# Local attention scores of a tile: from two halves of four heads to one run of own scores and one of edge scores

### Which function is being tuned?

```python
def local_attn(x, Wqkv, Wout):            # W = 64, H = 8, DH = 64
    qkv = x @ Wqkv.T
    q, k, v = map(towin, jnp.split(qkv, 3, axis=-1))
    ke, ve = (expand(k), expand(v))       # each window with the one before and the one behind
    sim = jnp.einsum('bhnid,bhnjd->bhnij', q, ke) * SCALE
    sim = jnp.where(valid[None, None, :, None, :], sim, -1000000000.0)
    attn = jax.nn.softmax(sim, axis=-1)
    o = jnp.einsum('bhnij,bhnjd->bhnid', attn, ve)
    return o @ Wout.T

def route(x, routing_token, num_tokens):
    s = jnp.einsum('bnd,rd->brn', x, routing_token).reshape(x.shape[0], x.shape[1])
    def body(ab, _):                      # 50 iterations
        a = EPS * (logk - jax.nn.logsumexp((s + bb) / EPS, axis=-1, keepdims=True))
        bb = -jax.nn.relu(s + a)
    ...
    sel_scores, sel_idx = jax.lax.top_k(scores, num_tokens)

# the whole, on x of 4 x 1024 x 256
x = x + tanh(g_xattn) * cross_attention(layernorm(x), ctx_768)
y = layernorm(x)
light = local_attn(_ln(y, ln_w, ln_b), Wqkv, Wout_l)
sq, iq = route(y, rt_q, 128); skv, ikv = route(y, rt_kv, 256)
heavy = heavy_attn(y[iq], y[ikv], skv, ...) * sq
x = x + tanh(g_ffn) * (null_q, with heavy at iq, + light)
```

### What does the change do?

The own scores of all 8 heads are made in one run, then the edge scores of heads 0 to 3, then those of heads 4 to 7; the semaphore that tells VectorE of a finished half is raised twice, as before, behind each half's edges. The routing pass that stood between the halves comes behind all scores. The waits for PSUM banks stand before the own scores of each half.

```diff
--- before.py
+++ after.py
@@ -1190,22 +1190,24 @@
                                 ins = pe.matmul(found_ps[:, 2 * r:2 * r + 2], hot[:, r % 2, t], tk[:, r, t], start=(t == 0), stop=(t == TB - 1))
                             ins.then_inc(found, 1)
 
-                def score(t, g):
-                    if t >= 1:
-                        pe.wait_ge(exp_made, 2 * (b * TB + t) - 1 + g)
-                    both = [(2 * g + i, j, slice(DH * j, DH * (j + 1))) for i in range(2) for j in range(2)]
-                    for p, j, rows in both:
+                def score(t):
+                    heads = [(p, j, slice(DH * j, DH * (j + 1))) for p in range(HP) for j in range(2)]
+                    for p, j, rows in heads:
+                        if t >= 1 and j == 0 and p % 2 == 0:
+
+                            pe.wait_ge(exp_made, 2 * (b * TB + t) - 1 + p // 2)
                         pe.matmul(head_bank(2 * p + j)[:, OWN[j]], QT[rows, p, P * t:P * (t + 1)],
                                   KT[rows, p, P * t:P * (t + 1)], start=True, stop=True)
-                    for w, near in enumerate((2 * t - 1, 2 * t + 2)):
-                        for p, j, rows in both:
-                            out = head_bank(2 * p + j)[W * w:W * (w + 1), SIDE[j]]
-                            if 0 <= near < 2 * TB:
-                                ins = pe.matmul(out, QT[rows, p, P * t + W * w:P * t + W * (w + 1)],
-                                                KT[rows, p, W * near:W * (near + 1)], start=True, stop=True)
-                            else:
-                                ins = pe.matmul(out, ones[rows], masked[rows], start=True, stop=True)
-                    ins.then_inc(scored, 1)
+                    for g in range(2):
+                        for w, near in enumerate((2 * t - 1, 2 * t + 2)):
+                            for p, j, rows in heads[4 * g:4 * g + 4]:
+                                out = head_bank(2 * p + j)[W * w:W * (w + 1), SIDE[j]]
+                                if 0 <= near < 2 * TB:
+                                    ins = pe.matmul(out, QT[rows, p, P * t + W * w:P * t + W * (w + 1)],
+                                                    KT[rows, p, W * near:W * (near + 1)], start=True, stop=True)
+                                else:
+                                    ins = pe.matmul(out, ones[rows], masked[rows], start=True, stop=True)
+                        ins.then_inc(scored, 1)
 
                 pe.wait_ge(ylo_made, b * TB + HB)
                 for n in range(GH):
@@ -1218,9 +1220,8 @@
                 for t in range(TB + 3):
                     u, v = t - 2, t - 3
                     if t < TB:
-                        score(t, 0)
+                        score(t)
                         slot(t, 0)
-                        score(t, 1)
                     if t < 2:
                         for n in fills(t):
                             project(n)
```

### What did one profiled run look like?

One profiled execution on the slowest core, in us unless ns is written; L12 is line 12 of the kernel. 1 busy time (PEld: TensorE's weight loads), 2 busy tenths in 40 slices (PEclk: granted clock), 3 DMA queues, 4 the chain that ended last, 5 costly groups with the idle time before them and its releaser, 6 DMA issues. The chain is left out here.

```text
span 972.0 us, 20438 instructions
## 1 busy us (share of the span) xinstructions
PE 862.3 (89%) x7222; PEld 731.1 (75%) x7222; DVE 513.7 (53%) x1454; ACT 541.0 (56%) x2125; POOL 257.3 (26%) x208
## 2 busy tenths in 40 slices
PE   4889989998999993898999989998998999698985
PEld 3689978997998982676887778776887678566644
DVE  2557757767766666434453344535766645434422
ACT  2678767857876872456554564554553466343312
POOL 3023313313322333013230224202440146431000
PEclk9999999999999997799999989999999999899976
DMA  9500100000000012000010001100010032100000
GB/s 267 175 26 25 41 16 22 33 33 11 32 33 12 33 34 71 1 1 12 24 45 12 1 12 34 45 1 1 29 39 23 1 115 66 61 23 6 5 6 5
DMA packets 31684, 34.89 MB, mean 36 GB/s; under 512 B 4145, under 2 KB 29809, under 8 KB 31601
## 3 DMA queue, kind: packets, MB, share of 16 engines
q1 hardware_dynamic: 29920, 30.80, 9.8%
q0 software_dynamic: 960, 2.62, 0.9%
q10 hardware_dynamic: 720, 0.39, 0.2%
HBM read 16.50 MB, written 13.11 MB: 30 GB/s over the span
## 5 line engine op out<-in xcount | busy, mean ns | idle before, releaser
L276 ACT ACTIVATE cross_probs<-psum,cross_mx 128x77 f32<-128x77 f32 x512 | 159.1, 360 | 57.4 <-DVE cross_mx L355 57.2
L711 POOL TENSOR_TENSOR window_E<-window_E,window_wrc 128x768 f32<-128x768 f32 x64 | 92.6, 1466 | 274.5 <-DVE window_wrc L1076 267.6
L779 ACT ACTIVATE window_E<-psum,window_wmx 128x192 f32<-128x192 f32 x256 | 104.8, 435 | 80.5 <-DVE window_wmx L1026 80.5
L202 POOL TENSOR_TENSOR cross_probs<-cross_probs,cross_rc 128x1232 f32<-128x1232 f32 x32 | 72.3, 2261 | 231.1 <-DVE cross_rc L396 231.1
L276 ACT ACTIVATION_READ_ACCUMULATOR cross_probs<-psum,cross_mx 128x1 f32 x512 | 124.0, 242 | 0.0
L510 PE MATMUL psum<-cross_Uhi,cross_pThi 128*128 128x256 f32 x320 | 93.2, 291 | 7.8 <-DVE cross_pTlo L363 7.8
L510 PE MATMUL psum<-cross_Uhi,cross_pTlo 128*128 128x256 f32 x320 | 90.5, 283 | 0.0
L510 PE MATMUL psum<-cross_Ulo,cross_pThi 128*128 128x256 f32 x320 | 90.5, 283 | 0.0
L1168 PE MATMUL psum<-window_ysplit,window_Whi 128*128 128x512 f32 x256 | 78.9, 414 | 5.0 <-DVE window_ysplit L852 2.6
L510 PEld LDWEIGHTS psum<-cross_Uhi,cross_pThi 128*128 128x128 f32 x320 | 60.9, 190 | 9.5 <-issue 6.7
L1026 DVE TENSOR_REDUCE window_wmx<-psum 128x4 f32<-128x768 f32 x64 | 59.6, 955 | 15.7 <-PE psum L1204 14.0
(11 more groups left out here) (248 smaller groups left out, 2025.2 us busy)
## 6 DMA issues: line engine op xcount, KB each, us to landing
all_XR<-x SPq DMA_DIRECT2D x4, 1024.0 KB, 12.8
x_rows<-cross_x1b SPq DMA_DIRECT2D x32, 128.0 KB, 1.7
all_XR<-cross_x1b SPq DMA_DIRECT2D x32, 128.0 KB, 2.0
z_rows<-all_XR SPq DMA_DIRECT2D x32, 128.0 KB, 1.7
out<-window_outb SPq DMA_DIRECT2D x32, 128.0 KB, 1.7
window_Wst<-WqkvT SPq DMA_DIRECT2D x1, 1536.0 KB, 6.4
cross_WqT<-xWqT SPq DMA_DIRECT2D x1, 1024.0 KB, 17.7
cross_Wo<-xWo SPq DMA_DIRECT2D x1, 1024.0 KB, 12.2
```

The lines of the kernel that those rows point to most:

```text
L202: pool.tensor_tensor(pr, pr, cols(rc[:, t % 2], M), ALU.mult).then_inc(probs_made, 1)
L276: ins = act.activation(probs[:, t % 4, at], banks_s[j][:, M * hd - c0:M * (hd + 1) - c0], ACT.Exp, bias=mx[:, t % 2, hd:hd + 1], accum_out ...
L711: pool.tensor_tensor(e, e, cols(rc[:, t % 2, 4 * g:4 * g + 4], 3 * W), ALU.mult).then_inc(probs_made, 1)
L779: ins = act.activation(E[:, t % 3, h], head_bank(h), ACT.Exp, bias=mx[:, t % 2, h:h + 1], accum_out=sm[:, t % 2, h:h + 1])
```

### How fast was the old version?

| | |
|---|---|
| time, median of 3 runs | 979.1 us (975.36 to 988.06) |
| the profiled execution: time, span | 973.83 us, 972.0 us |
| granted TensorE clock, mean | 0.957 of full |
| TensorE busy | 862.3 us (89%) |
| TensorE weight loads busy | 731.1 us (75%) |
| ScalarE busy | 541.0 us (56%) |
| VectorE busy | 513.7 us (53%) |
| GpSimd busy | 257.3 us (26%) |
| 410 to 840 us (about the windowed stage): span, TensorE busy | 430.00 us, 401.17 us |

### Faster or slower?

Run time went up by 0.77%.

The changed kernel takes 989.0 us (median of 20 runs, 977.6 to 992.3) against 979.1 us before (median of 20, 973.7 to 989.3). The ratio is 1.0077, 95% interval 1.0047 to 1.0106: slower by 0.8%, about 7.5 us (4.6 to 10.4).

A forecast was written before the change was run, and what follows sets the result against it. The prediction took TensorE to set the pace, with a serial chain behind the late pass lengthening some tiles: 12 x 0.6 = 7 us lost, 20 x 0.2 = 4 us less, a rest of +3 us, so 982 us, range 974 to 991.

The forecast's parts named there:

- within 2%: Whole kernel: the outcome class of a time within 2% of before, given a chance of 0.92.
- the +3 of the sum: Windowed stage: 7 us lost in 12 tiles and 4 us less in the other 20, a rest of +3 us.
- The late pass delays VectorE's maxima: Behind the scores: VectorE's routing sum waits for the moved pass before the maxima, about 0.85 us later.
- The saving per change of tile shape: TensorE's scores: joining halves saves one change each way, about 0.2 us a tile, 6 us over 32 if TensorE stays the limit.
- Twelve tiles that each lose 0.6 us: First two batches, six of each eight tiles: chain grows by 0.85 us, gives back 0.2; 12 x 0.6 = 7 us lost.
- the margin: Before the edge transposes: about 0.2 us from the end of the first probability copies to the transposes' start.
- The other 20 tiles, taken to gain 0.2 us each: Tiles with projections between and the third batch keep 0.2 us; last batch's gain is eaten; 20 x 0.2 = 4 us less.
- The way to 970 us: Whole stage: shape change costs about 0.35 us, chain margin exceeds 0.2 us, TensorE stays the limit; no separate chance given.

### Why the sum of the prediction was near and its cause was not

The prediction was 982 us, 3 us over the 979 us of before, with a range of 974 to 991 that held the measured 989.0. The direction and "within 2%" held. The measured loss, 7.5 us (4.6 to 10.4) by the ratio 1.0077, is more than double the +3 of the sum, and most of it came from something that the sum did not have. That the range held is in that part luck.

**The main cause: half clock behind a longer wait.** In tile 2 of the first two batches (tiles counted from 0) TensorE's wait for the edge transposes, the four small transposes that need ScalarE's copies, grew from 1.30 to 2.45 us, and its granted clock fell from 2.4 to 1.2 GHz for 10.2 us at each wait. The tile went from 8.22 to 11.73 us. With the wait filled by 12 unused transposes, the data got ready no sooner, but the clock stayed full, the tile took 8.90 us, and the kernel was level with before (ratio 0.9993, 0.9945 to 1.0040). With that tile's scores in the old order and all else changed, the ratio was 0.9974 (0.9927 to 1.0021). In a fit of the times of seven kernels (before, the change and five variants of it, 112 runs) over the granted clock of each run, a microsecond at half clock cost 0.40 us. The change has 16.5 us more of it than before (122 against 105.5), by that slope 6.6 us of time (5.8 to 8.2 by the slopes of single kernels, 0.35 to 0.50), and at equal half-clock time the two kernels are 0.9 us (error 0.4) apart, the change ahead. Within these errors the measured loss is the clock. The long wait alone does not always bring it: with only the routing pass moved, the same wait of 2.45 us left the clock full in the first batch and halved it in the second, in two traces. The Trainium skill, "TensorE: Matmul & The Clock Gate", Part 1, says that the gate sets the clock by how busy TensorE has been; the trace agrees, with 1.00 granted behind the filled wait and 0.51 behind the open one. The Trainium skill, "TensorE: Matmul & The Clock Gate", Terms, prices throttled time at one less the granted share, here a half; the fit over these runs gives 0.40, and that decides here.

**The late pass delays VectorE's maxima: held.** The prediction had 0.85 us, the trace has 0.72 (1.68 to 2.40 us behind the first own score). In VectorE's program the routing sum that needs the pass stands ahead of the maxima, and they wait with it. With the sum put between the maxima of the two halves, steady tiles took 8.19 us instead of 8.91, and the kernel 0.9922 (0.9879 to 0.9964) of before.

**The saving per change of tile shape: held in kind, too small.** Estimated at 0.2 us a tile from the gaps between weight loads, it is 0.33 us (2.10 us for two halves, 1.77 for the joined runs). The Trainium skill, "TensorEngine Tiling (Array Packing)", Key Properties, says that a change of tiling mode drains TensorE; 0.33 us for fewer such changes fit that, though no run here shows a drain by itself. Joining alone, with the pass kept early, took 0.9995 (0.9956 to 1.0033) of before.

**Twelve tiles that each lose 0.6 us: this step failed.** It read one steady tile and took it for all six of a batch that have transposes behind the scores. Tiles 5 and 6 of the first two batches grew by 0.34 to 0.42 us, tiles 3 and 4 became 0.3 to 1.4 us shorter, and tile 2 grew by 3.51. In the steady tile that was read, the margin was mis-sized as well. The prediction took it to the weight load of the edge transposes, 0.2 us, but their matmuls started 0.21 us after that load, behind TensorE's other work. An estimate of that margin: with the change the transposes start 0.66 us after ScalarE's copies begin (493.61 to 494.27 us), so before they could have started at 483.84 us (the copies began at 483.18), and started at 484.13, a margin of 0.29 us. The delay of 0.72 less 0.29 is 0.43 us, and they start 0.44 us later. The steady tile's wait is short because eight matmuls of the output projection stand ahead of it; tile 2 has none, and its wait of 1.30 us was there to be read before. The prediction spoke of a margin of 0.2 us there too, and of no clock.

**The other 20 tiles, taken to gain 0.2 us each: in part.** Tiles 0 and 1 of the first two batches gained 0.42 to 0.43 us each. In the third batch steady tiles did not change (8.17 us), so the 0.2 us predicted for them wasn't there; TensorE now waits 0.16 us at the edge transposes. Its first three became 0.79, 0.33 and 0.83 us shorter, part of it because a half-clock stretch of 3.4 us stood there before. In the last batch half 0 was ready 0.45 us later, as predicted (0.4), but the steady tiles grew by 0.20 to 0.28 us, where a gain that is just eaten was predicted: TensorE now waits 0.32 to 0.39 us there. The 18 of these tiles that can be read (the last tile of a batch reaches beyond it) are 2.2 us shorter together, against 4 predicted for 20.

**The way to 970 us.** The prediction named it: a saving of 0.35 us a tile and a chain with more margin. The saving came, 0.33 us, but the margin of about 0.29 us did not cover the 0.72 us of delay, and TensorE waited.

**What the time alone could not show.** With only the pass moved, and the halves kept, the windowed stage took 437 us (429.5 before) and steady tiles 9.24 us, yet the ratio was 0.9972 (0.9923 to 1.0021). The runs of this kernel had 87 us at half clock against 105.5; at equal clock the edit costs 6.0 us (error 0.5).

**Left open.** The last stage, the same code everywhere, had 34 us at half clock in the trace of before and 58 us in that of the change, and took 124.1 and 133.2 us. The kernel with the wait filled had 34 us in it and the one with tile 2 as before 58. What sends a run one way or the other was not tried, nor whether the change shifts the odds. The 16.5 us more that the change's runs have at half clock on average are about as many as the two traces differ by in the windowed stage (40.8 against 23.8 us, counting each stretch where it begins); that this repeats in every run is not shown. Nor is it shown why the same wait halves the clock in one batch and not in another.

### What carries over to other kernels?

Before moving a small matmul behind a long run, see which in-order engine consumes it and what stands behind that consumer in its queue; reorder the consumer with it. Read the waits at the irregular steps of a loop (first and last, those where a stage of the pipeline is still missing), as they have the longest gaps and no neighbour's work to hide in. Where a wait of TensorE can't be shortened, see the granted clock behind it; and when two kernels are within 1%, compare them at equal granted clock.

### What the hardware did that was not expected

- The same wait can leave the clock alone or halve it. In tile 2 of the first two batches, over the eight traces: waits of 1.07 and 1.30 us (six) brought no half clock; 1.66 us brought 3.4 us of it both times; 1.93 us once in two; 2.45 us brought 10.2 us of it in four of six. In the later batches waits as long did less: 2.20 us in tile 2 of the third (once) brought none, and 2.05 us in tile 2 of the last brought 3.4 us of it once in five.
- Twelve transposes of 1.51 us together kept the clock up through a wait of TensorE that would else have been 2.45 us.
